# Eight adjacency row blocks loaded into the empty half of the transposed matrix, four loaded in place behind its stores

**Profile.** How to read it: one execution, slowest core, us unless ns; L and a number is a source line. 1 busy time by engine, 2 the same in 40 slices (tenths; PEclk the granted TensorE clock), 3 DMA queues, 4 the chain that set the end, 5 groups by cost and what they waited for, 6 DMA issues and landing times.

```text
span 326.4 us, 6156 instructions
## 1 busy us (share of the span) xinstructions
PE 307.3 (94%) x2222; PEld 225.8 (69%) x2222; DVE 218.9 (67%) x326; ACT 186.1 (57%) x286; POOL 106.7 (33%) x111
## 2 busy tenths in 40 slices
PE   8999889947999977999999999999999999999996
PEld 4999778635533322566666666467777789999996
DVE  5869978760443556999999984789999887010101
ACT  1759986534514226999999961169999776000000
POOL 2010102234347675888886333435300000000000
PEclk9999995975999999999999999999999999999999
DMA  7999599969999995046889975200333356330112
GB/s 258 419 408 421 218 331 419 415 239 388 378 415 419 418 410 185 23 147 212 278 295 324 368 247 188 76 10 5 131 131 130 117 197 203 136 127 0 34 33 65
DMA packets 29099, 75.22 MB, mean 230 GB/s; under 512 B 6506, under 2 KB 13068, under 8 KB 27404
## 3 DMA queue, kind: packets, MB, share of 16 engines
q1 hardware_dynamic: 19076, 56.19, 46.0%
q0 software_dynamic: 9728, 18.37, 16.4%
q10 hardware_dynamic: 264, 0.26, 0.2%
HBM read 71.89 MB, written 19.15 MB: 279 GB/s over the span
## 4 chain that ended last, share of the span: by engine, by line
PE 75%; DMA 13%; ACT 4%; SPq 3%; DVE 2%; issue 2%; DVEq 0%; ACTq 0%; POOLq 0%
PE ps L609 29%; PE ps L641 18%; PE ps L621 18%; DMA adj_t<-big 6%; DMA adj_t<-reg_sq 5%; PE ps L428 3%; ACT big L681 3%; DMA ring<-adj_t,slot_idx 3%; SPq L282 3%; PE ps L553 2%; DVE big L1015 1%; PE ps L445 1%; PE ps L492 1%; PE ps L499 1%; PE ps L438 1%
## 5 line engine op out<-in xcount | busy, mean ns | idle before, releaser
L609 PE MATMUL ps<-ring,den_now 128*128 128x512 f32 x256 | 121.7, 607 | 5.4 <-DMA ring<-adj_t,slot_idx 2.2
L1015 DVE SCALAR_TENSOR_TENSOR big<-big,goes_on,ps 128x1024 f32 x64 | 81.7, 1277 | 47.0 <-PE ps L609 46.4
L394 POOL DMA_INDIRECT ring<-adj_t,slot_idx x64 | 77.1, 1204 | 67.0 <-PE ps L609 43.0
L609 PEld LDWEIGHTS ps<-ring,den_now 128*128 128x128 f32 x256 | 44.9, 192 | 53.9 <-issue 46.5
L621 PEld LDWEIGHTS ps<-table,big 128*128 128x128 f32 x512 | 61.7, 192 | 12.9 <-issue 12.4
L621 PE MATMUL ps<-table,big 128*128 128x128 f32 x512 | 62.2, 275 | 0.0
L641 PEld LDWEIGHTS ps<-row_bc,big 128*128 128x128 f32 x512 | 59.3, 192 | 2.9 <-issue 2.9
L641 PE MATMUL ps<-row_bc,big 128*128 128x128 f32 x512 | 60.6, 275 | 0.0
L759 ACT ACTIVATE den_now<-reg_w,slot_np,slot_gp 128x128 f32 x64 | 30.5, 485 | 29.7 <-PE ps L609 20.1
L1026 DVE SCALAR_TENSOR_TENSOR reg_n<-row_bc,w_inv,big 128x1024 f32<-128x1024 f32 x32 | 41.0, 1281 | 1.6
L681 ACT COPY big<-ps 128x512 f32<-128x512 f32 x64 | 32.9, 630 | 15.2 <-PE ps L428 13.5
(11 more groups left out here) (185 smaller groups left out, 172.8 us busy)
## 6 DMA issues: line engine op xcount, KB each, us to landing
adj_t<-big SPq DMA_DIRECT2D x16, 1024.0 KB, 14.5
big<-adj_t SPq DMA_DIRECT2D x32, 512.0 KB, 4.1
ring<-in_adj SPq DMA_DIRECT2D x12, 1024.0 KB, 10.4
big<-in_adj SPq DMA_DIRECT2D x4, 1024.0 KB, 18.4
reg_w<-in_x SPq DMA_DIRECT2D x2, 512.0 KB, 4.5
ring<-adj_t,slot_idx POOLq DMA_INDIRECT x64, 7.6
xw_dram<-table SPq DMA_DIRECT2D x1, 1024.0 KB, 13.6
row_bc<-s_line_dram SPq DMA_DIRECT2D x1, 1024.0 KB, 16.6
```

Of the source, the lines that this page charges most:

```text
L394: nc.gpsimd.indirect_dma_start(out=half_slots[k], out_offset=None, in_=adj_t[h], in_offset=bass.IndirectOffsetOnAxis(ap=slot_idx[:, s:s + ...
L609: nc.tensor.matmul(ps[:, b + c, :], den_now[:, k, :], half_slots[k][:, c * CH:(c + 1) * CH], start=True, stop=True).then_inc(num_done, 1)
L1015: V.scalar_tensor_tensor(out=part, in0=part, scalar=goes_on[:, s:s + 1], in1=ps[:, b:b + HC, :].rearrange("p b n -> p (b n)"), op0=ALU.mul ...
```

**Old kernel.**

| what | value |
|---|---|
| median of 3 runs | 330.23 us (329.81 to 331.32) |
| the profiled execution | 328.1 us |
| its span | 326.4 us |
| PE busy | 307.3 us, 94% of the span |
| DVE busy | 218.9 us, 67% |
| ACT busy | 186.1 us, 57% |
| POOL busy | 106.7 us, 33% |
| bytes moved | 75.22 MB, mean 230 GB/s |
| chain that ended last | PE 75%, DMA 13%, ACT 4%, SPq 3%, DVE 2%, issue 2% |

**Computes.**

```python
h = jnp.maximum(_layernorm(x, axis=-1), 0.0)
XW = jnp.matmul(h, W)
s_col = jnp.matmul(XW, a[0, :f])
s_row = jnp.matmul(XW, a[0, f:])
Z1 = jax.nn.leaky_relu(s_row[:, None] + s_col[None, :], negative_slope=0.01)
den = jnp.exp(Z1)
num = jnp.matmul(adj, den)
att = jnp.where(num != 0, den / jnp.where(num != 0, num, 1.0), 0.0)
out = x + jnp.matmul(adj, jnp.matmul(att, XW))
```

**Change tried.**

- Row blocks 0 to 7 are loaded into the second half of `big` (block r into tiles 2r and 2r+1), 8 to 11 into the ring. None of these twelve loads waits for anything.
- Row blocks 12 to 15 are loaded into their final columns of `big`, untransposed, in pieces of 512 B; their loads are issued right behind the eight stores of the first half and do not wait for these to land. PE turns them from there, and ACT writes the turned block over the raw one.
- ACT's exponentials move from behind turn 5 to behind turn 9.
- Turns 13, 14 and 15 move: before, turn 12 stood in the last turns of the counting loop, 13 behind the first use of the rank, 14 ahead of step 0, 15 behind step 0. Now turn 12 stands behind the spread of the sorted weights, 13 ahead of step 0, 14 behind step 0 and 15 behind step 1. Dummy matmuls on zeros are put on PE in two places: 7 just ahead of the first use of the rank, and 8 where turn 13 was.
- Turn 1 is split around the spread of the column scores, and the counts are spread over fewer turns.
- The first eight gathers wait for turns 8 to 11 and not for 12 to 15.
- The stores of the second half wait until 3k+4 steps are done, for piece k, where they waited for 2k. The gathers of XW, their scaling, the row exponentials and the second half's carries come one to four steps later.

```diff
 
-    COUNTS_AFTER = {3: (0,), 4: (1,), 5: (2,), 6: (3,), 7: (4,), 8: (5,), 9: (6,), 10: (7, 8), 11: (9, 10),
-                    12: (11, 12, 13, 14, 15)}
-    EXPS_AFTER = 5
+    COUNTS_AFTER = {3: (0,), 4: (1,), 5: (2,), 6: (3,), 7: (4, 5), 8: (6,), 9: (7, 8), 10: (9, 10),
+                    11: (11, 12, 13, 14, 15)}
+    EXPS_AFTER = 9
     RING = 4
...
     LAG = 5
-    XW_LEAD = 9
+    XW_LEAD = 11
+    XW_AT = 10
     SKIP = 4 * N
...
 
-    H1_TURN = {0: T - 1}
-    ROW_EXP_AT = 9
-    H1_CARRIES = {2 + k: (2 * k, 2 * k + 1) for k in range(T // 2)}
-    H1_CARRIES_AT = 10
+    H1_TURN = {0: T - 2, 1: T - 1}
+    ROW_EXP_AT = 13
+    H1_CARRIES = {3 + k: (2 * k, 2 * k + 1) for k in range(T // 2)}
+    H1_CARRIES_AT = 11
 
...
         ld_adj = [sem(f"ld_adj{s}") for s in range(RING)]
-        ld_wide = [sem(f"ld_wide{s}") for s in range(RING)]
+        ld_late = [sem(f"ld_late{s}") for s in range(RING)]
+        ld_wide = [sem(f"ld_wide{r}") for r in range(T // 2)]
         adj_t_stored = [sem("adj_t_stored0"), sem("adj_t_stored1")]
...
         gathered = [sem(f"gathered{k}") for k in range(HALF_RING)]
-        xw_gathered = [sem(f"xw_gathered{t}") for t in range(T)]
+        xw_gathered = [sem(f"xw_gathered{t}") for t in range(T // 2)]
         reloaded = [[sem(f"reloaded{h}_{t}") for t in range(T // 2)] for h in range(2)]
...
             def load_row(r):
-                s = r % RING
-                if RING <= r < 2 * RING:
-                    sp.dma_start(big[:, 2 * s:2 * s + 2, H:N],
-                                 adj[r * P:(r + 1) * P, :].rearrange("p (t i) -> p t i", t=2)).then_inc(ld_wide[s], 16)
-                    return
-                if r >= 2 * RING:
-
-                    sp.wait_ge(adj_turned, ((r - 2 * RING if r < 3 * RING else r - RING) + 1) * C)
-                sp.dma_start(ring[:, s, 0:N], adj[r * P:(r + 1) * P, :]).then_inc(ld_adj[s], 16)
-
-            for r in range(T - 2):
+                rows = adj[r * P:(r + 1) * P, :]
+                if r < T // 2:
+                    sp.dma_start(big[:, 2 * r:2 * r + 2, H:N], rows.rearrange("p (t i) -> p t i", t=2)).then_inc(
+                        ld_wide[r], 16)
+                elif r < T - RING:
+                    sp.dma_start(ring[:, r % RING, 0:N], rows).then_inc(ld_adj[r % RING], 16)
+                else:
+                    sp.dma_start(big[:, :, r * P:(r + 1) * P], rows.rearrange("p (t k) -> p t k", k=P)).then_inc(
+                        ld_late[r % RING], 16)
+
+            for r in range(T - RING):
                 load_row(r)
...
                 store_piece(0, k)
+            for r in range(T - RING, T):
+                load_row(r)
+
             sp.wait_ge(s_line_ok, 1)
             sp.dma_start(s_line_dram.rearrange("o (t p) -> (o t) p", p=P), s_line).then_inc(s_stored, 16)
-            sp.wait_ge(adj_t_stored[0], 16 * PIECES)
-            for r in range(T - 2, T):
-                load_row(r)
 
...
             for k in range(PIECES):
-                if k:
-
-                    sp.wait_ge(num_done, 2 * k * HC)
+                sp.wait_ge(num_done, (3 * k + 4) * HC)
                 store_piece(1, k)
...
                     out=table[:, J, 0:FO], out_offset=None, in_=xw_dram,
-                    in_offset=bass.IndirectOffsetOnAxis(ap=node_sorted[:, J:J + 1], axis=0)).then_inc(xw_gathered[J], 16)
+                    in_offset=bass.IndirectOffsetOnAxis(ap=node_sorted[:, J:J + 1], axis=0)).then_inc(xw_gathered[J // 2], 16)
 
...
 
-                    pool.wait_ge(adj_turned, (T - RING + k // 2 + 1) * C)
+                    pool.wait_ge(adj_turned, (T - 2 * RING + k // 2 + 1) * C)
                 if g == S:
...
                 gather(g)
-                if g == HALF_RING:
+                if g == XW_AT:
                     pool.wait_ge(xw_stored, 16)
                     pool.wait_ge(node_sorted_ok, 1)
-                if g >= HALF_RING and g % 2 == 0 and g < HALF_RING + 2 * T:
-                    gather_xw((g - HALF_RING) // 2)
+                if g >= XW_AT and g % 2 == 0 and g < XW_AT + 2 * T:
+                    gather_xw((g - XW_AT) // 2)
 
...
                 if g == 0:
-                    if RING <= r < 2 * RING:
-                        pe.wait_ge(ld_wide[r % RING], 16)
+                    if r < T // 2:
+                        pe.wait_ge(ld_wide[r], 16)
+                    elif r < T - RING:
+                        pe.wait_ge(ld_adj[r % RING], 16)
                     else:
-                        pe.wait_ge(ld_adj[r % RING], max(r // RING, 1) * 16)
+                        pe.wait_ge(ld_late[r % RING], 16)
                 if r:
...
                     t = g * G + k
-                    if RING <= r < 2 * RING:
-                        tile = half_of(1, 2 * (r % RING) + t // (T // 2), t % (T // 2) * P, P)
+                    if r < T // 2:
+                        tile = half_of(1, 2 * r + t // (T // 2), t % (T // 2) * P, P)
+                    elif r < T - RING:
+                        tile = ring[:, r % RING, t * P:(t + 1) * P]
                     else:
-                        tile = ring[:, r % RING, t * P:(t + 1) * P]
+                        tile = big[:, t, r * P:(r + 1) * P]
                     last = nc.tensor.transpose(ps[:, C + g, k * P:(k + 1) * P], tile, ident[:])
...
 
-            turn_adj(1)
+            for g in range(2):
+                turn_group(1, g)
             pe.wait_ge(nat_ok, 1)
...
                 spread(c_nat, c, (c + 2) % C, col_done)
+            for g in range(2, C):
+                turn_group(1, g)
             turn_adj(2)
...
                 count_later(t)
-            for r in range(4, T - 3):
+            for r in range(4, T - RING):
                 turn_adj(r)
...
 
+            keep_warm(2, 7)
             pe.wait_ge(bound_in_ok, 1)
             nc.tensor.matmul(ps[:, 1, 0:T], ones[:], bound_in, start=True, stop=True).then_inc(bound_done, 1)
-            turn_adj(T - 3)
+            keep_warm(2, 8)
 
...
             nc.tensor.transpose(ps[0:T, 1, P:2 * P], w_sorted[:], ident[:]).then_inc(w_line_turned, 1)
+            turn_adj(T - 4)
             pe.wait_ge(carry_sb_ok, 1)
...
             spread(w_sorted, 1, 2, w_bc_done)
-            turn_adj(T - 2)
+            turn_adj(T - 3)
             pe.wait_ge(w_line_ok, 1)
...
 
-            for r in range(4, T - 2):
+            for r in range(4, T - RING):
                 copy_turned(r)
...
             def scale_xw(J):
-                act.wait_ge(xw_gathered[J], 16)
+                act.wait_ge(xw_gathered[J // 2], 32)
                 nc.scalar.mul(table[:, J, 0:FO], table[:, J, 0:FO], w_sorted[:, J:J + 1]).then_inc(xw_ok, 1)
...
             copy_w(0, 2)
+            copy_turned(T - 4)
             act.wait_ge(slot_s_ok, 1)
...
                 den(g)
-            copy_turned(T - 2)
+            copy_turned(T - 3)
             for g in range(G, DEN_LEAD):
```

**Effect.** New time over old: 0.985, so faster.

| | before | after |
|---|---|---|
| median, us | 330.02 (4 runs, 327.85 to 331.32) | 325.28 (4 runs, 324.23 to 325.79) |
| ratio after / before, 95% interval | | 0.985 (0.981 to 0.989) |
| profiled execution, us (its span) | 328.1 (326.4) | 325.61 (323.8) |
| PE busy, share of the span | 307.3 us, 94% | 306.2 us, 95% |
| step 0 starts, us | 78.82 | 77.75 |

What follows compares the result with a forecast made beforehand. PE runs almost without a gap from step 0, so step 0's start, work between steps and stalls set the end. Gains 6 - 2.3 + 3.4 + 0.4 = 7.5 us give 322.7 us, range 318.0 to 328.0.

Steps and rivals of the forecast that it cites:

- The largest term: Ahead of step 0: an earlier first gather lets step 0 start near 73 us instead of 78.82, 6 us gained.
- The eight stores of the first half: First half's stores: start at 38 us instead of about 41, 8.4 MB at 417 GB/s in 20.1 us, landing near 59.
- The four in-place blocks: Loads of row blocks 12 to 15 behind the stores: 4.2 MB, 10.1 us more at 417 GB/s, to about 69.
- The first gather goes out near 67: Ahead of step 0: gather near 67 us, no longer sharing engines for long; step 0 near 73, 6 us gained.
- The forecast's rival: In-place 512 B loads at half rate, to about 79 us, delay step 0 to near 80: 332.5 us; slower by over 0.5%: 0.09.
- The first gathers take 8.8 us: Before step 0 in the kernel before: first gathers take 8.80 us because they share the engines with row blocks 14 and 15.
- One turn more: Between the steps on PE: one more turn stands there, 2.3 us lost.
- PE's stalls from 110 to 126 us: PE idle 3.45 us of 16 there; earlier bytes and spread second-half stores take back nearly all, 3.4 us.
- A shorter step 0: Step 0 on PE, which took 3.75 us, becomes shorter: 0.4 us gained.

**Why the prediction was right in the total and wrong in where it came from.**

The forecast was 7.5 us faster, 322.7 us, with a range of 318 to 328; the kernel took 325.28 us. Direction and range held. The largest term failed.

The main cause of the measured gain is the pacing of the second half's stores. With that one wait changed in the kernel before and nothing else, it took 324.1 us against 330.3; with all of the change but that, 328.1 us; with everything, 325.3. The mechanism shows from 108 to 136 us: eight stores of 1 MB, let go one every two steps, kept the DMA engines full (share 0.97, 382 GB/s from 110 to 126 us). The gathers issued from 108 to 126 us took a median of 14.8 us to land, and PE stood still for 4.3 us in the profiled execution of before. A 128 KB store of the second carries, whose source ACT may write over only when it has landed, took 14.8 us too (13.7 in the changed kernel without the pacing). With the stores paced in the changed kernel, the gathers took 4.7 us, ACT did not wait for the small store, and PE was idle there for 1.5 us. With the pacing alone in the kernel before, the gathers took 8.1 us and PE was idle for 2.7, but the small store still took 13.8: there it is the gathers that came sooner. How much of the 6.2 us of the pacing alone lies in which wait is not shown: the profiled execution of before was among its fastest and has only part of it.

Step by step:

- The eight stores of the first half begin at 38 us and land near 59. Right in substance: they began at 37.1, and the last had landed at 60.7. The copies up to turn 7 ran without the exponentials, the engines carried 279 GB/s from 36 to 41 us where they carried 105, and with the late loads left out they fell to 86 GB/s from 57 us on.
- The four in-place blocks take 10.1 us more, at 417 GB/s, to about 69. Wrong: the last landed at 76.4 us. In pieces of 512 B the engines moved 304 GB/s at a full share; with pieces of 2 KB in the same columns, 355 and then 394. The Trainium skill, page "DMA: Bandwidth & Descriptors", section "Specifications", puts the smallest transfer for full rate at 512 B; these runs show it differently for such loads, 304 against 417 GB/s, and the measurement decides.
- The first gather goes out near 67 and step 0 starts near 73, 6 us gained. This is the step that failed: 69.72 us and 77.75, 1.07 us gained. The carry store (128 KB of extra rows that the gathers read), issued at 61.2 us, landed after 7.55 us, together with block 13, and the gather then shared the engines with what was left of them. With the four loads left out, the gather went out at 64.9 us, step 0 started at 71.0, and the kernel took 316.8 us. So the four loads cost step 0 6.8 us. Without them it starts 7.8 us sooner than in the kernel before (70.98 for 78.82). The forecast had the carry store wait "in part" and gave that no price of its own.
- The forecast's rival had the right mechanism, loads in small pieces that hold back the carry store and the gathers, and too high a price: step 0 near 80 and a slower kernel, 332.5 us. The rate fell to 0.73 of 417, not to half.
- The first gathers take 8.8 us because they share the engines with blocks 14 and 15. In part. With no late loads at all the first one was in within 6.1 us (64.92 to 70.98), but the median over those of the first stretch is still 7.7 us, against 8.6 before: they also share with one another.
- One turn more costs 2.3 us. Nearly: 1.7. It was priced by the last turn in the kernel before, which spans 2.26 us; the chains count 1.75 to 2.06 for a turn among the steps.
- PE's stalls from 110 to 126 us give back 3.4 us. Right in size for the profiled pair: 3.3 us between the second half's carries and the first `product`. But by the medians it is the term that makes the result: without the pacing the kernel is 2.8 us slower, and with the pacing alone 6.2 us faster than before.
- A shorter step 0 gives 0.4 us. No: step 0 took 3.75 us before and after. In the changed kernel PE had been idle for 6.2 us ahead of it, and the mean granted clock from 70 to 79 us was 0.79 (0.50 before, the lower of its two levels). With the late loads left out PE had been idle for 0.9 us ahead of step 0, and it took 1.96 us at a clock of 1.00.
- The dummy matmuls, which the forecast gave no price, have none: without them the clock falls to a mean of 0.60 from 49 to 57 us, and the time is 325.6 us.

On the carry store, the Trainium skill, page "DMA: Bandwidth & Descriptors", section "Queues, rings and completion order", says that a transfer's completion increment lands only after every earlier write of that DMA engine, across its queues. The traces agree in that the small store, on ACT's queue, came in together with a large load on SP's: at 68.8 us with row block 13 at 68.7 in the changed kernel, both at 67.4 without the dummy matmuls, at 70.3 with block 14 at 70.1 with the loads in pieces of 2 KB. With the four loads left out it was in within 4.25 us. But it did not wait for all that was issued ahead of it: with those pieces, block 15 was issued 2.5 us ahead of the store (58.3 and 60.8 us) and landed 2.3 us behind it. Nor did the better rate bring step 0 forward in that run, which took 329.5 us: the store landed 1.5 us later than with small pieces, and two turns that had to wait for all four blocks stood in front of step 0.

What is left open: why the store came in with block 13 in one kernel and with block 14 in the other. The order "carry store first, late loads behind it" was not tried, so how much of the 6.8 us it would bring is not known. Nor is it shown that the early load order helps once the stores are paced: pacing alone took 324.1 us and the full change 325.3, and their intervals overlap.

**What to carry to other kernels.**

Large stores that nobody needs soon should be let go at the rate of the work, not as early as their sources allow: one changed wait was worth 6.2 us in the kernel before and 2.8 us in the changed one. A small transfer on the critical path can wait for large ones in flight on another queue (here 7.55 us for at most 4.25), so count the megabytes in flight at its issue, not only its own size. And price a load by its contiguous piece: a full DMA share says that the engines are busy, not that they move bytes at the full rate.

**What the runs showed of the hardware.**

- DMA rate at a share of 0.98 to 1.05, HBM to SBUF with pieces of 512 B, mostly: 296 to 310 GB/s; of 2 KB: 394; the rows and stores in long pieces: 400 to 420.
- A 128 KB store needs 4.25 us or less with little in flight, 7.55 us with two of the 1 MB loads in flight and a third being issued (landing with the second), 13.7 to 14.8 us among 1 MB stores and gathers.
- A gather of 128 rows of 4 KB, issued from 108 to 126 us, takes a median of 14.8 us to land among the unpaced stores of the kernel before, 4.7 among the paced ones of the changed kernel.
- Issuing the loads in pieces of 512 B held SP itself: from 45.8 to 69.1 us for four of them, so that the small store of the row scores came out at 69.2 us, where it was 51.5 before. With pieces of 2 KB it came out at 59.9.
